# Gated cross-attention block: the x1 transpose between scores and values, the FFN one step later, late FFN products through ScalarE and Pool

**Profiler page.** The page is one execution under the profiler, slowest core; times in us unless marked ns, Lnnn a source line. Parts: engine busy times, 40 slices in busy tenths (PEclk is TensorE's granted clock), DMA queues, the critical chain, the costliest instruction groups (busy, mean ns, idle before and its releaser), DMA issues.

```text
span 242.6 us, 7587 instructions
## 1 busy us (share of the span) xinstructions
PE 224.2 (92%) x2874; PEld 185.3 (76%) x2874; DVE 169.1 (70%) x445; ACT 93.9 (39%) x186; POOL 113.8 (47%) x252
## 2 busy tenths in 40 slices
PE   4898964999999999999999999999999999998693
PEld 3686854778888888888888888888888887876582
DVE  7845225269865866887868866775577888888674
ACT  3365752344535354444344354433333323322110
POOL 8798935233435445355355554322222352443633
PEclk9999997699999999999999999999999999999978
DMA  6799999956799779868995697659947860612611
GB/s 219 224 255 316 280 301 270 240 128 153 214 272 247 223 209 266 233 165 229 260 239 174 188 280 177 168 157 269 235 107 181 232 176 24 197 46 82 181 46 65
DMA packets 89060, 48.09 MB, mean 198 GB/s; under 512 B 71232, under 2 KB 84928, under 8 KB 89024
## 3 DMA queue, kind: packets, MB, share of 16 engines
q1 hardware_dynamic: 38528, 34.49, 48.5%
q10 hardware_dynamic: 50496, 13.11, 24.1%
HBM read 26.61 MB, written 20.97 MB: 196 GB/s over the span
## 4 chain that ended last, share of the span: by engine, by line
PE 81%; DMA 4%; ACT 4%; DVE 4%; issue 2%; SPq 1%; ACTq 1%; POOL 1%; POOLq 0%; DVEq 0%
PE p_proj L909 27%; PE p_score L854 14%; PE p_value L886 13%; PE p_out L986 8%; PE p_ffn L1004 5%; PE p_tr L938 4%; PE p_tx L971 4%; PE p_tx L867 4%; DMA attn_t<-in_L_xattn_wv_w 2%; DVE x_t L771 2%; ACT x_t L586 1%; DMA attn_in<-scratch_attn 1%; ACT nat L560 1%; DMA scratch_attn<-attn_t 1%; ACTq L540 1%
## 5 line engine op out<-in xcount | busy, mean ns | idle before, releaser
L600 ACT ACTIVATE probs_t<-p_tx,half_bias 128x256 f32<-128x256 f32 x64 | 27.0, 474 | 49.9 <-PE p_tx L867 49.9
L452 POOL TENSOR_SCALAR var<-mv 128x1 f32<-128x1 f32 x32 | 7.1, 222 | 74.9 <-DVE mv L796 74.9
L854 PE MATMUL p_score<-k_z,q_z 128*32 128x64 f32 x1024 | 37.0, 297 | 3.3 <-DVE xc_t L733 3.3
L560 ACT ACTIVATE nat<-p_proj,bias_col 128x512 f32<-128x512 f32 x48 | 33.7, 701 | 11.0 <-ACT nat L560 5.5
L886 PE MATMUL p_value<-v_z,probs_t 128*32 128x68 f32 x1024 | 36.5, 295 | 0.5 <-ACT probs_t L600 0.5
L986 PE MATMUL p_out<-wo_t,attn_in 128*128 128x256 f32 x128 | 33.9, 388 | 2.0 <-DMA attn_in<-scratch_attn 2.0
L854 PEld LDWEIGHTS p_score<-k_z,q_z 128*32 128x32 f32 x1024 | 28.6, 143 | 8.7 <-issue 5.6
L586 ACT ACTIVATE x_t<-p_tx 128x256 fp32r<-128x256 f32 x32 | 12.3, 384 | 55.6 <-PE p_tx L971 55.6
L886 PEld LDWEIGHTS p_value<-v_z,probs_t 128*32 128x32 f32 x1024 | 30.4, 126 | 1.1 <-ACT probs_t L600 0.7
L909 PE MATMUL p_proj<-xc_t,wk_t 128*128 128x512 f32 x96 | 29.9, 454 | 0.8 <-DVE xc_t L727 0.8
L741 DVE SCALAR_TENSOR_TENSOR x_all<-p_ffn,gain,x_all 128x256 f32<-128x256 f32 x32 | 15.2, 476 | 19.6 <-PE p_ffn L1004 19.6
(11 more groups left out here) (102 smaller groups left out, 348.2 us busy)
## 6 DMA issues: line engine op xcount, KB each, us to landing
scratch_k<-nat ACTq DMA_DIRECT2D x16, 256.0 KB, 5.1
scratch_v<-nat ACTq DMA_DIRECT2D x16, 256.0 KB, 4.1
k_z<-scratch_k SPq DMA_DIRECT2D x64, 64.0 KB, 2.7
scratch_q<-nat ACTq DMA_DIRECT2D x16, 256.0 KB, 3.3
v_z<-scratch_v SPq DMA_DIRECT2D x32, 128.0 KB, 3.0
q_z<-scratch_q SPq DMA_DIRECT2D x16, 256.0 KB, 4.2
scratch_attn<-attn_t SPq DMA_DIRECT2D x8, 512.0 KB, 4.8
attn_in<-scratch_attn SPq DMA_DIRECT2D x16, 256.0 KB, 3.4
```

Source lines behind the costliest of these rows:

```text
L560: act.activation(to, src, ACT.Identity, bias=bias_col[:, c:c + 1]).then_inc(nat_ready, 1)
L600: act.activation(probs_t[:, e % 2, :, half, :], p_turn.rearrange("p (k i) -> p k i", i=HEADS), ACT.Exp, bias=half_bias[:, half:half + 1]). ...
L854: last = pe.matmul(cols[32 * sq:32 * sq + 32, s2, sl, :, :], q_z[:, g % 2, :, :, :].rearrange("p a i r -> p (a i) r")[:, :, r], k_z[:, g % ...
```

**Old kernel.**

- Median of 3 runs (lowest to highest): 246.53 us (245.87 to 246.54)
- The profiled execution: its time, its span: 244.35 us, 242.6 us
- TensorE matmul, busy: 224.2 us (92%)
- VectorE, ScalarE, Pool, busy: 169.1 (70%), 93.9 (39%), 113.8 us (47%)
- Chain of waits that ended last: TensorE 81%, DMA 4%, ScalarE 4%, VectorE 4%

**Computes.**

```python
q = _linear(_layernorm(x), wq_w, wq_b); k = _linear(ctx, wk_w, wk_b); v = _linear(ctx, wv_w, wv_b)
# reshaped to (B, L, HEADS, head_dim)
scores = jnp.einsum('bhid,bhjd->bhij', q, k) * scale     # heads against heads, per token
out = jnp.einsum('bhij,bhjd->bhid', softmax(scores), v)
x = x + jnp.tanh(g_xattn[0]) * _linear(out, fo_w, fo_b)                     # x1
x = x + jnp.tanh(g_ffn[0]) * jnp.einsum('bsi,oi->bso', _layernorm(x), w_ternary * scale)
```

**Patch.** TensorE transposes x1 right after the scores instead of after the values, and VectorE takes the low part before the values' results. The FFN's lag is 22 instead of 21, so there is one step more. For tiles 14 to 29 ScalarE writes the FFN's products, scaled, to a buffer and Pool adds them to x1; for the other tiles VectorE does both in one instruction as before. The gains have four places instead of two. Pool adds the bias before it works out a step's gain instead of after. x is loaded two steps in front instead of three.

```diff
-LAG = dict(ln1=0, turn=1, project=5, score=13, value=14, out=20, x1t=21, ffn=21)
+LAG = dict(ln1=0, turn=1, project=5, score=13, value=14, out=20, x1t=21, ffn=22)
-AHEAD = 3
+AHEAD = 2
+LATE = range(14, 30)
+        y_part = xn[:, 0:2, :]
...
 # Pool
-                if o >= 2:
-                    pool.wait_ge(y_ready, o - 1)
+                if o >= 4:
+                    pool.wait_ge(y_ready, o - 3)
...
+            def add_y(f):
+                if f == LATE[0]:
+                    pool.wait_ge(y_ready, f)
+                pool.wait_ge(y_scaled, f - LATE[0] + 1)
+                nc.gpsimd.tensor_tensor(x_all[:, f % SLOTS, :], x_all[:, f % SLOTS, :], y_part[:, f % 2, :], ALU.add
+                                        ).then_inc(y_ready, 1)
...
+                f = at(s - 1, "ffn")
+                if f in LATE:
+                    add_y(f)
+                o = s + 5 - LAG["out"]
+                if 0 <= o < NT:
+                    add_bias(o)
                 o = at(s, "out")
                 if o is not None:
                     gains2(o)
-                o = s + 5 - LAG["out"]
-                if 0 <= o < NT:
-                    add_bias(o)
...
 # ScalarE
+            def scale_y(f):
+                act.wait_ge(ffn_done, f + 1)
+                act.wait_ge(gain2_done, f + 1)
+                if f >= LATE[0] + 2:
+                    act.wait_ge(y_ready, f - 1)
+                act.activation(y_part[:, f % 2, :], p_ffn[:, 0:D], ACT.Copy, scale=gain2[:, f % 4:f % 4 + 1]
+                               ).then_inc(y_scaled, 1)
+
             def step(s):
+                f = at(s - 1, "ffn")
+                if f in LATE:
+                    scale_y(f)
...
 # VectorE
                 f = at(s - 1, "ffn")
-                if f is not None:
+                if f is not None and f not in LATE:
+                    if f == LATE[-1] + 1:
+                        dve.wait_ge(y_ready, f)
...
+                o = at(s, "x1t")
+                if o is not None:
+                    dve.wait_ge(x1_hi, o + 1)
+                    dve.tensor_tensor(x1_t[:, o % 2, 1, :], p_x1t, x1_t[:, o % 2, 0, :].bitcast(F32),
+                                      ALU.subtract).then_inc(x1_lo, 1)
                 v = at(s, "value")
...
-                o = at(s, "x1t")
-                if o is not None:
-                    dve.wait_ge(x1_hi, o + 1)
-                    dve.tensor_tensor(x1_t[:, o % 2, 1, :], p_x1t, x1_t[:, o % 2, 0, :].bitcast(F32),
-                                      ALU.subtract).then_inc(x1_lo, 1)
...
 # TensorE
                 e = at(s, "score")
                 if e is not None:
                     scores(e)
-                v = at(s, "value")
-                if v is not None:
-                    values(v)
                 o = at(s, "x1t")
...
                     last.then_inc(x1_turned, 1)
+                v = at(s, "value")
+                if v is not None:
+                    values(v)
...
                     pe.wait_ge(x1_lo, f + 1)
-                    if f >= 1:
+
+                    if f - 1 in LATE:
+                        pe.wait_ge(y_scaled, f - LATE[0])
+                    elif f >= 1:
                         pe.wait_ge(y_ready, f)
```

More of the change, by code:

```diff
@@ L92, in gated_block @@
         rstd2 = sb("rstd2", [P, 2])
-        gain2 = sb("gain2", [P, 2])
+        gain2 = sb("gain2", [P, 4])
         neg_half = sb("neg_half", [P, 4])
@@ L188, in gated_block @@
         y_ready = sem("y_ready")
+        y_scaled = sem("y_scaled")
         weights = [wk, wv, wq, wo, wf]
@@ L457, in gains2 @@
                     pool.wait_ge(setup_chain, 4)
-                if o >= 2:
-                    pool.wait_ge(y_ready, o - 1)
+                if o >= 4:
+                    pool.wait_ge(y_ready, o - 3)
                 pool.wait_ge(rstd2_done, o + 1)
-                nc.gpsimd.tensor_tensor(gain2[:, i:i + 1], rstd2[:, i:i + 1], scal[:, 4:5], ALU.mult
+                nc.gpsimd.tensor_tensor(gain2[:, o % 4:o % 4 + 1], rstd2[:, i:i + 1], scal[:, 4:5], ALU.mult
                                         ).then_inc(gain2_done, 1)
+            def add_y(f):
[4 more added lines that the diff above has]
+                                        ).then_inc(y_ready, 1)
             def add_bias(o):
@@ L741, in step @@
                     dve.scalar_tensor_tensor(out=x_all[:, f % SLOTS, :], in0=p_ffn[:, 0:D],
-                                             scalar=gain2[:, f % 2:f % 2 + 1],
+                                             scalar=gain2[:, f % 4:f % 4 + 1],
                                              in1=x_all[:, f % SLOTS, :], op0=ALU.mult, op1=ALU.add).then_inc(y_ready, 1)
```

**Predicted.** TensorE was taken as the bound up to the last projections, with no idle time. 1.7 us gained before the end against 1.9 us lost at it gave 246.53 + 0.2, about 246.7 us, range 245.1 to 248.3.

**After the run.** Slower: a run takes 1.6% more time than it did.

| | before | after |
|---|---|---|
| Median (lowest to highest) of 4 runs each | 246.53 us (245.87 to 247.02) | 249.42 us (248.51 to 250.22) |
| The profiled execution: its time, its span | 244.35 us, 242.6 us | 250.22 us, 248.5 us |

The ratio, of the fast runs on record, is 1.0161, with a 95% interval of 1.0113 to 1.0210; it is not the quotient of the two medians, which is 1.0117 (2.9 us). The change makes the kernel slower, by 2.8 to 5.2 us on that interval. The two profiled executions lie 5.9 us apart, more than the medians do. The one of before was faster than any of its timed runs, and the one of after was the slowest of its four, so the traces are used for where time goes, not for the total.

What follows compares the result with a forecast made beforehand.

Steps and rivals of the forecast that it cites:

- the new order ... should change nothing there: On TensorE up to the last projections: no idle time to give back, so new order and later x load change nothing.
- The wait goes: 8 x 0.15 = 1.2 us.: Steps 37 to 44: the transposed scores' 0.16 us wait for x1's low part goes, 1.2 us saved in all.
- One FFN fewer lies ahead of the last values: 0.47 us.: Ahead of the last values: all FFNs are a step later, so one fewer lies there, 0.47 us more gained.
- The last group's attention outputs come back 1.7 us sooner.: Before the end: the vanished wait (1.2 us) and one FFN fewer (0.47) bring them back 1.7 us sooner.
- The end: 4.1 us from the last x1 to the last add instead of 2.2.: After last x1: Pool's gain 2.0, its tile 29 add 0.75, VectorE's tile 30 0.5, last FFN 0.75; 1.9 us more.
- The way to a slower time that was named, Pool and ScalarE stalling the tail: Tail: their new instructions stall every step, late steps gain only half, 248.3 us; slower by over 0.3% had chance 0.36.

**Why the prediction was wrong.**

The prediction was 246.7 us, no clear change (245.1 to 248.3); measured were 249.42 us against 246.53, ratio 1.0161 (1.0113 to 1.0210).

**The main cause.** Scores and values are matmuls of 128*32, which use 32 of the array's columns each; x1's two transposes are 128*128. Between scores and values TensorE now leaves the one kind for the other and comes back. That pair of crossings costs 0.25 to 0.31 us in every step where TensorE is the bound (steps 22 to 36, those with projections and an x1). With nothing changed but this order, the kernel took 249.2 us against 245.3 (ratio 1.0128, 1.0088 to 1.0167), and a step with one chunk of projections 6.05 us instead of 5.80; over steps 22 to 36 that is 3.98 us of trace. With the order put back in the changed kernel, such a step took 5.80 us, and the ratio to before was 1.0024 (0.9988 to 1.0060). Two rivals fell: TensorE's waits for x1 put in that place, without the transposes, left the steps at 5.80; and one transpose instead of two in that place cost the same 0.25, while the two transposes in two separate places cost 0.51. So the price goes by crossings, some 0.13 us each on the average, not by met waits and not by the work moved. The Trainium skill, TensorEngine Tiling (Array Packing), Key Properties, says that changing the tiling mode, not just the tile, drains TensorE; the runs agree that a change costs time, 0.25 us for a change and back. No row shows a drain as such; what the rows of both kernels show, in the steps with projections (121 to 178 us), is that at each crossing the next weights begin to load together with their first matmul, and between matmuls of one kind 0.02 to 0.24 us ahead of it.

**The step that failed: "the new order ... should change nothing there"**, where TensorE has no idle time. The argument was that an engine with no idle time has none to give back, so that another order costs nothing; the cost of the new order was put at nothing. It was 3.98 us: TensorE was 100% busy in both kernels in steps 22 to 36, and the loss lay inside that busy time. With one FFN fewer it is 3.51 us net.

**"The wait goes: 8 x 0.15 = 1.2 us."** Half right. The wait of the transposed scores for x1's low part did go in the eight late steps, those without projections, and gave 0.22 us each (output projection to next transpose 1.19 to 0.97 us). But the extra crossings took it back: a late step went from 4.31 to 4.27 us, 0.47 us in all eight, with one 0.1 us longer wait of before among them.

**"One FFN fewer lies ahead of the last values: 0.47 us."** Right: with the order put back in the changed kernel, step 22 took 6.72 us instead of 7.20, 0.48 less.

**"The last group's attention outputs come back 1.7 us sooner."** Wrong, by the main cause: in the traces they came at 233.13 us instead of 229.28.

**The end: 4.1 us from the last x1 to the last add instead of 2.2.** Right, 4.06 measured, and the chain ran as told: Pool's gain, its add of tile 29, VectorE's tile 30, the last FFN. With tiles 27 to 29 left to VectorE as before, Pool's 0.75 us went, but the stretch was still 3.3 us: two FFNs and the add between them then lay in a row behind the last x1, since the FFN comes a step later.

**The way to a slower time that was named, Pool and ScalarE stalling the tail, is not how it came.** From the last x1 but one to the last it took 1.88 us in the kernel after and 1.91 before, and with the same work on Pool and ScalarE, the order put back, the ratio was 1.0024.

**What stays open.** The total of all but the order is +0.6 us with an interval of -0.3 to +1.5 us (ratio 1.0024), while the traces give +1.4 (1.84 at the end less 0.47). The later load of x was not tried alone; with it, and the order put back, step lengths were those of before, but for the FFN that left step 22. That the two kinds are told apart by the 32 columns, and not by something else in which they differ, is read from the rows; no run puts other work of 128*32 between scores and values.

**What to carry to other kernels.**

When small matmuls that use part of the array are to stand beside whole-array ones, count the changes from one kind to the other in a step, and keep each kind together: an order that fills a wait can cost more in crossings than the wait was worth. Compare start-to-start times, not busy shares, when an engine shows no idle time, and look whether its weight loads still run ahead. And when a stage is put a step later, look at what of it then lies in a row behind the last tile.

**What the runs showed of the hardware that was not expected.**

A pair of crossings, from 128*32 matmuls to 128*128 ones and back, cost 0.25 to 0.26 us in most steps at full granted clock (0.27 to 0.31 in four of them), two pairs 0.51, and none of it appears as idle time of the matmuls: TensorE was busy for 16.00 of 16.00 us in such a stretch of the kernel after:

```profile
134.00:150.00 16.00, 16.00 (x191) 13.04 (x190) 12.05 (x31) 6.18 (x14) 7.24 (x19) 1.00 0.84 225
```

(windows view; columns are the stretch, its length, the busy time and count of TensorE, its weight loads, VectorE, ScalarE and Pool, the granted clock, the DMA share and GB/s). It shows in the weight loads, which in these steps run ahead of their matmuls elsewhere (by 0.02 to 0.24 us): at the crossings of one step of the kernel after they began with them, after 0.17 to 0.21 us without a load. And a wait that the profile put at 0.16 us gave back 0.22 when it was taken away.
